# 64 experts on one core: down products dealt out behind the gate-up, and three 192-column products in one accumulator

## What was changed

The gate-up's product of high weights with both parts of x is now two 192-column products into the same 192 columns of PSUM, beside the third; the copy `xlC` and the sum `guC` are gone, and silu and the product read PSUM. The down products of expert e-1 are dealt out one by one behind the k steps of tiles 0 and 1 of expert e, and the splits, loads and stores of the other engines are put in an order that goes with it. The core of the diff:

```diff
-                            mm(PS[0:r, b0 + u, 0:2 * CAP], w_part(par, 0, lo, r),
-                               xT[:, par, k, :, :].rearrange("p t n -> p (t n)"), start=(k == 0), stop=False)
-                            last = mm(PS[0:r, b0 + u, 0:CAP], w_part(par, 1, lo, r), xT[:, par, k, 0, :],
-                                      start=False, stop=(k == KH - 1))
...
+            def down_product(e, par, n):
+
+                m, c, t = n // 6, n // 3 % 2, n % 3
+                pa, pb = ((0, 0), (0, 1), (1, 0))[t]
+                r = MT[m]
+                if n == 0:
+                    pe.wait_ge(s_wdl, 3 * (e + 1))
+                    if not isinstance(e, int) or e > 0:
+                        pe.wait_ge(s_ot, 2 * e)
+                    else:
+                        pe.wait_ge(s_res, NTOK)
+                if n % 6 == 0:
+                    pe.wait_ge(s_alo, 3 * e + m + 1)
+                ins = mm(PS[0:HC, 4 + c, :], actC[0:r, par, pa, m, c * HC:(c + 1) * HC],
+                         w_part(par, pb, WGU + m * H, H, r), start=(m == 0 and t == 0), stop=(m == 2 and t == 2))
+                if m == 2 and t == 2:
+                    ins.then_inc(s_cd, 1)
+
+            def gate_up_tile(e, par, m, back):
+
+                b0, r = cbank(par, m).start, MT[m]
+                if not isinstance(e, int) or e > 0 or m == 2:
+                    pe.wait_ge(s_cac, 3 * e + m - 1)
+                for u in range(2):
+                    for k in range(KH):
+                        if m == 0 and u == 0:
+                            pe.wait_ge(s_wgl, KH * e + k + 1)
+                        lo = k * 2 * M + u * M + m * P
+                        for pa, pb in ((0, 0), (0, 1), (1, 0)):
+                            last = mm(PS[0:r, b0 + u, 0:CAP], w_part(par, pa, lo, r), xT[:, par, k, pb, :],
+                                      start=(k == 0 and pa == pb), stop=(k == KH - 1 and pa == 1))
+                        if u == 1 and k == KH - 1:
+                            last.then_inc(s_cgu, 1)
+                        if back and m < 2:
+                            down_product(e - 1, 1 - par, 9 * m + 4 * u + k)
+                if back and m < 2:
+                    down_product(e - 1, 1 - par, 9 * m + 8)
+
+            def stepC(e, par, back, more):
                 pe.wait_ge(s_xlo, 2 * (e + 1))
...
+                gate_up_tile(e, par, 0, back)
                 if more:
                     turn_x(e + 1, 1 - par)
...
+                gate_up_tile(e, par, 1, back)
+                gate_up_tile(e, par, 2, back)
...
-                def keep_x_lo(m):
-
-                    act.wait_ge(s_cgu, 3 * e + m + 1)
-                    at_least(act, s_cg, 3 * e + m - 2 if not isinstance(e, int) or e > 0 else 0)
-                    nc.scalar.activation(xlC[0:MT[m], m, :, :], PS[0:MT[m], cbank(par, m), CAP:2 * CAP],
-                                         ACT.Copy).then_inc(s_cxlc, 1)
...
+                nc.scalar.activation(suC[0:MT[m], m, :], PS[0:MT[m], cbank(par, m).start, 0:CAP], ACT.Silu).then_inc(s_csu, 1)
...
-                    v.tensor_tensor(guC[0:MT[m], m, :, :], PS[0:MT[m], cbank(par, m), 0:CAP], xlC[0:MT[m], m, :, :],
-                                    ALU.add).then_inc(s_cg, 1)
...
+                v.tensor_tensor(acC[0:MT[m], m, :], PS[0:MT[m], cbank(par, m).start + 1, 0:CAP], suC[0:MT[m], m, :], ALU.mult).then_inc(s_cac, 1)
```

More of the change, by code:

```diff
@@ L233, in build @@
         acC = c_("acC", [P, 3, CAP], F32)
-        guC = c_("guC", [P, 3, 2, CAP], F32)
         c_ = region(hTg_at)
         actC = c_("actC", [P, 2, 2, 3, CAP], F32R)
-        xlC = c_("xlC", [P, 3, 2, CAP], F32)
         ot = c_("ot", [HC, 2, 2, H], F32)
@@ L298, in build @@
         s_xg = [sem(f"expert_rows_loaded{i}") for i in range(2)]
-        s_whi, s_wlo = sem("w_hi"), sem("w_lo")
+        s_wgh, s_wgl = sem("gateup_w_hi"), sem("gateup_w_lo")
+        s_wdh, s_wdl = sem("down_w_hi"), sem("down_w_lo")
         s_tx, s_xhi, s_xlo = sem("x_turned"), sem("xT_hi"), sem("xT_lo")
-        s_cxlc, s_cg = sem("x_lo_part_copied"), sem("expert_gateup_summed")
         s_cgu, s_csu, s_cac = sem("expert_gateup_done"), sem("expert_silu"), sem("expert_product")
@@ L389, in _, with load_gu, load_d @@
             b2_load(1, 1)
-            def load_w(e, par):
-                first_two = isinstance(e, int) and e < 2
-                wait_apart(sp, s_wlo, 0 if first_two else 7 * (e - 2) + KH)
+            def load_gu(e, par):
+                if not isinstance(e, int) or e > 1:
+                    wait_apart(sp, s_wgl, KH * (e - 1))
                 o = par * WE
                 sp.dma_start(raw[:, o:o + WGU], wgu[bass.ds(e, 1)].rearrange("o p n -> (o p) n")).then_inc(s_raw[par], 16)
-                wait_apart(sp, s_wlo, 0 if first_two else 7 * (e - 1))
+            def load_d(e, par):
+                if not isinstance(e, int) or e > 1:
+                    wait_apart(sp, s_wdl, 3 * (e - 1))
+                o = par * WE
                 sp.dma_start(raw[:, o + WGU:o + WGU + 2 * H], wdA[bass.ds(e, 1)].rearrange("o p n -> (o p) n")).then_inc(s_rawd[par], 16)
@@ L414, in _ @@
                     sp.wait_ge(s_over, 1)
-                    load_w(g - 4, g - 4)
+                    load_gu(g - 4, g - 4)
+                    load_d(g - 4, g - 4)
                 if g == 5:
@@ L429, in store_last @@
                 sp.dma_start(last_rows[bass.ds(e, 1), :], ot[HC - 1:HC, par, 1, :]).then_inc(s_last[par], 16)
-            for e in (2, 3):
-                load_w(e, e % 2)
-            store_last(0, 0)
+            load_gu(2, 0)
+            load_gu(3, 1)
+            load_d(2, 0)
             with sp.Fori(0, E // 2 - 2) as it:
                 for p in range(2):
-                    load_w(2 * it + 4 + p, p)
-                    store_last(2 * it + 1 + p, 1 - p)
-            for e in (E - 3, E - 2):
+                    load_gu(2 * it + 4 + p, p)
+                    load_d(2 * it + 3 + p, 1 - p)
+                    store_last(2 * it + p, p)
+            load_d(E - 1, 1)
+            for e in (E - 4, E - 3, E - 2):
                 store_last(e, e % 2)
@@ L561, in add_rows @@
                                             compute_op=ALU.add).then_inc(s_add, 16)
-            for e in range(2):
-                gather_rows(e + 2, e)
-                add_rows(e, e)
+            gather_rows(2, 0)
+            gather_rows(3, 1)
+            add_rows(0, 0)
             with pool.Fori(0, E // 2 - 2) as it:
@@ L567, in _ @@
                     gather_rows(2 * it + 4 + p, p)
-                    add_rows(2 * it + 2 + p, p)
-            add_rows(E - 2, 0)
-            add_rows(E - 1, 1)
+                    add_rows(2 * it + 1 + p, 1 - p)
+            for e in (E - 3, E - 2, E - 1):
+                add_rows(e, e % 2)
             for r in range(8):
@@ L673, in _, with hi_gu, hi_d @@
             stepB(NGRP - 1, 1, False)
-            def hi_w(e, par, k):
+            def hi_gu(e, par, k):
                 lo, n, r = W_CHUNKS[k]
-                if k == KH:
-                    act.wait_ge(s_rawd[par], (e - par) * 16 + 32)
[L680 to L685, removed]
+                if k == 0:
+                    act.wait_ge(s_raw[par], (e - par) * 8 + 16)
+                    if not isinstance(e, int) or e > 1:
+                        act.wait_ge(s_cgu, 3 * (e - 1))
+                nc.scalar.activation(w_part(par, 0, lo, n, r), raw[0:r, par * WE + lo:par * WE + lo + n], ACT.Copy).then_inc(s_wgh, 1)
+            def hi_d(e, par, i):
+                lo, n, r = W_CHUNKS[KH + i]
+                if i == 0:
+                    act.wait_ge(s_rawd[par], (e - par) * 16 + 32)
+                    if not isinstance(e, int) or e > 1:
+                        act.wait_ge(s_cd, 2 * (e - 1))
+                nc.scalar.activation(w_part(par, 0, lo, n, r), raw[0:r, par * WE + lo:par * WE + lo + n], ACT.Copy).then_inc(s_wdh, 1)
             def hi_x(e, par, b_):
@@ L692, in hi_x @@
                                      PS[:, b_, 0:2 * CAP].rearrange("p (k n) -> p k n", k=2), ACT.Copy).then_inc(s_xhi, 1)
-            def stepC(e, par, more):
-                if more:
-                    wait_w(e + 1, 1 - par)
-                    hi_w(e + 1, 1 - par, 0)
-                def keep_x_lo(m):
-                    act.wait_ge(s_cgu, 3 * e + m + 1)
-                    at_least(act, s_cg, 3 * e + m - 2 if not isinstance(e, int) or e > 0 else 0)
-                    nc.scalar.activation(xlC[0:MT[m], m, :, :], PS[0:MT[m], cbank(par, m), CAP:2 * CAP],
-                                         ACT.Copy).then_inc(s_cxlc, 1)
[L705 to L715, removed]
-                if more:
[L717 to L725, removed]
@@ new lines, in silu, with hi_act @@
+            def silu(e, par, m):
+                act.wait_ge(s_cgu, 3 * e + m + 1)
+                if not isinstance(e, int) or e > 0:
+                    act.wait_ge(s_cac, 3 * e + m - 2)
```

(161 more changed lines are left out.)

## The computation

```python
buf = jnp.zeros((E * C, H), x.dtype).at[slot].set(x[tok]).reshape(E, C, H)
g = jnp.einsum('ech,emh->ecm', buf, Wg)
u = jnp.einsum('ech,emh->ecm', buf, Wu)
out = jnp.einsum('ecm,ehm->ech', jax.nn.silu(g) * u, Wd).reshape(E * C, H)
yk = out[slot].reshape(T, K, H)
y = jnp.sum(yk * topk_w[..., None].astype(yk.dtype), axis=1)
```

## Baseline

| | us |
|---|---|
| median of 3 runs | 1201.58 (1199.18 to 1201.92) |
| span of the profiled execution | 1199.7 |
| TensorE matmul busy in the span | 1139.8 |
| VectorE busy | 867.0 |
| ScalarE busy | 735.6 |

### One profiled run, no edit

One profiled execution on the slowest core, in us unless ns is written; L12 is line 12 of the kernel. 1 busy time (PEld: TensorE's weight loads), 2 busy tenths in 40 slices (PEclk: granted clock), 3 DMA queues, 4 the chain that ended last, 5 costly groups with the idle time before them and its releaser, 6 DMA issues.

```text
span 1199.7 us, 25556 instructions
## 1 busy us (share of the span) xinstructions
PE 1139.8 (95%) x7221; PEld 1002.3 (84%) x7222; DVE 867.0 (72%) x1935; ACT 735.6 (61%) x1499; POOL 497.6 (41%) x457
## 2 busy tenths in 40 slices
PE   4999979999999699999999999999999999999992
PEld 4788866999999688889888898888988889888881
DVE  7687754764323288888888888888888888888861
ACT  3222243222211278888888888888888888888851
POOL 4444310007777324444344443444434444344423
PEclk9999989999999899999999999999999999999997
DMA  4453250114435168888788888888888888898838
GB/s 173 149 186 121 88 208 24 54 54 133 133 125 143 50 214 273 256 259 260 242 270 261 255 261 247 271 255 257 260 248 272 257 258 263 246 272 258 258 48 140
DMA packets 70511, 240.03 MB, mean 200 GB/s; under 512 B 13391, under 2 KB 15567, under 8 KB 61582
## 3 DMA queue, kind: packets, MB, share of 16 engines
q1 hardware_dynamic: 38446, 169.60, 42.1%
q0 software_dynamic: 32032, 70.01, 23.3%
HBM read 193.25 MB, written 48.46 MB: 201 GB/s over the span
## 4 chain that ended last, share of the span: by engine, by line
PE 81%; POOL 8%; issue 4%; DVE 2%; DMA 2%; ACT 1%; SPq 0%; POOLq 0%; DVEq 0%; ACTq 0%
PE PS L1535 24%; PE PS L1552 22%; PE PS L1537 11%; POOL slot_token L532 7%; PE PS L1284 5%; PE PS L1286 5%; PE PS L1285 5%; PE PS L1477 4%; PE PS L1431 2%; PE PS L1390 1%; PE PS L1314 1%; PE PS L1341 1%; DMA rows<-x_rows 1%; PE PS L1382 1%; POOL out L577 1%
## 5 line engine op out<-in xcount | busy, mean ns | idle before, releaser
L1535 PE MATMUL PS<-xT,parts 128*128 128x384 f32 (+1 forms) x1536 | 433.4, 353 | 0.0
L1537 PE MATMUL PS<-xT,parts 128*128 128x192 f32 (+1 forms) x1536 | 386.8, 252 | 0.0
L559 POOL DMA_INDIRECT out<-ot,tokc x128 | 186.1, 1454 | 382.7 <-ACT ot L741 349.0
L1190 DVE TENSOR_TENSOR parts<-raw,parts 128x704 fp32r<-128x704 f32 (+2 forms) x448 | 336.8, 797 | 2.1 <-ACT parts L680 0.3
L680 ACT ACTIVATE parts<-raw 128x704 fp32r<-128x704 f32 (+2 forms) x448 | 299.9, 711 | 4.2 <-PE PS L1431 4.2
L1535 PEld LDWEIGHTS PS<-xT,parts 128*128 128x128 f32 (+1 forms) x1536 | 275.1, 179 | 11.3
L1552 PE MATMUL PS<-parts,actC 128*96 128x512 f32 (+1 forms) x1152 | 280.9, 397 | 0.0
L1537 PEld LDWEIGHTS PS<-xT,parts 128*128 128x128 f32 (+1 forms) x1536 | 278.5, 181 | 2.8
L1552 PEld LDWEIGHTS PS<-parts,actC 128*96 128x96 f32 (+1 forms) x1152 | 181.2, 162 | 71.9 <-DVE actC L1232 0.5
L544 POOL DMA_INDIRECT xg<-token_rows,gtok x128 | 134.5, 1051 | 66.7 <-issue 38.4
L532 POOL DMA_INDIRECT slot_token<-tok_id,slot_of x96 | 96.7, 1007 | 138.8 <-DVE slot_of L1111 109.9
(11 more groups left out here) (206 smaller groups left out, 1482.1 us busy)
## 6 DMA issues: line engine op xcount, KB each, us to landing
raw<-wgu SPq DMA_DIRECT2D x64, 1408.0 KB, 6.1
raw<-wdA SPq DMA_DIRECT2D x64, 512.0 KB, 6.6
raw<-wdB SPq DMA_DIRECT2D x64, 192.0 KB, 8.0
xrow<-x_rows SPq DMA_DIRECT2D x8, 1024.0 KB, 6.2
token_rows<-rows SPq DMA_DIRECT2D x4, 1152.0 KB, 12.0
raw<-ctxT SPq DMA_DIRECT2D x4, 1024.0 KB, 10.1
out<-xrow SPq DMA_DIRECT2D x8, 512.0 KB, 2.8
out<-fb POOLq DMA_DIRECT2D x8, 512.0 KB, 12.0
```

The lines of the kernel that those rows point to most:

```text
L559: pool.indirect_dma_start(out, bass.IndirectOffsetOnAxis(ap=tokc[:, par, c:c + 1], axis=0), ot[:, par, c, :], None, bounds_check=T - 1, oo ...
L1190: v.tensor_tensor(w_part(par, 1, lo, n, r), raw[0:r, par * WE + lo:par * WE + lo + n], w_part(par, 0, lo, n, r).bitcast(F32), ALU.subtract ...
L1535: mm(PS[0:r, b0 + u, 0:2 * CAP], w_part(par, 0, lo, r), xT[:, par, k, :, :].rearrange("p t n -> p (t n)"), start=(k == 0), stop=False)
L1537: last = mm(PS[0:r, b0 + u, 0:CAP], w_part(par, 1, lo, r), xT[:, par, k, 0, :], start=False, stop=(k == KH - 1))
```

## A guess before measuring

TensorE, busy 699.97 of 700 us, was taken to bound the expert stage; 0.38 us more per expert, 24 us in 64, plus a few, on the kernel before gave 1230 us, 8 times in 10 between 1202 and 1256.

## Timing with the edit

Change in run time: +4.1%.

The changed kernel takes 1251.07 us (median) against 1200.43 us before; the ratio is 1.0406, 95% interval 1.0386 to 1.0426, so about 49 us more (1200.43 x 0.0406). Of its five executions three took 1246.5 to 1251.1 us; two, the profiled one among them (span 1438.7 us), took 1440.4 and 1443.0 us and are left out of the ratio, so that no trace shows one of the three.

A forecast was written before the change was run, and what follows sets the result against it.

The forecast's parts named there:

- off the path: Expert stage: the removed sums of halves and copies run on VectorE and ScalarE, so removing them takes nothing off TensorE's path.
- a group: Tiles 0 and 1: three short products, two at 0.110 and one at 0.089 us, together 0.309; a down product takes 0.234.
- The term: Gate-up matmuls: tiles 0 and 1 take 4.94 us for 4.58, tile 2 2.14 for 2.12; 0.38 us more per expert.
- the one on waits: Expert stage: matmuls follow each other without a gap, so no wait for the down product is left to hide.
- the few that 1230 had over the 24: Gate-up: a few us beyond the 24, if the short product really needs 0.12 us.
- The range: Whole kernel: 8 times in 10 between 1202 and 1256 us.
- The way to the other side: Gate-up: second same-weight load free, down products absorb loads around them, group 0.27 us, end near 1185; faster by over 0.3%: 0.10.

## Looking back

### Why it was slower, and where the prediction held

The main cause is the pitch (the distance between the starts) of the matmuls: three short products cost more than the long and the short one that they replace. With the three products alone put into the kernel before, and every other product left in its place, the kernel took 1251.43 us against 1200.47: an expert went from 11.53 to 12.34 us with TensorE busy throughout at a granted clock of 1.00, and 64 x 0.81 us is 52. The number of columns that stream is the same; what grew is the number of 128-column weight loads per step, from two to three. A 192-column product takes 0.111 us when a 128-column load stands behind it, which is also the distance of those loads in that run (0.110), and 0.091 with a 96-column one. The number of products alone does not do it: in the narrow tile, whose loads have 96 columns, three products cost 2.18 / 8 = 0.273 us per step where the pair cost 0.265. The Trainium skill, page "TensorE: Matmul & The Clock Gate", section "LDWEIGHTS (loading the stationary operand)", puts a load at its columns divided by 1.2, in ns, which makes an estimate of 107 ns for 128. The 0.111 us here agree with that, and so do two loads that began 0.11 us apart before the change.

Dealing the down products out is worth something. With the products kept as a pair, the down products dealt out and the gathers freed (their index computed earlier and no longer behind a scatter-add), the kernel took 1187.76 us, ratio 0.9888: a lap of 11.23 us for 11.53. That fits a load of a wide tile's weights (0.11 us) that runs under a 512-column product (0.234 us). That kernel leaves out a part of the output, and with it the copies and sums of halves on ScalarE and VectorE, so it prices the matmuls only; whether a complete kernel of this kind is faster was not tried. With three products the same dealing took a lap from 12.34 to 12.03 us.

The rest is order. With the index of the next gather moved ahead and no longer behind a scatter, and the three products kept, the kernel took 1237.73 us (ratio 1.0304), 12 us less than the changed kernel by the ratios (1.0406 - 1.0304). So the 49 us are 32 us of pitch (64 x 0.50), about 5 us at the start of the stage, and about 12 us of gathers that come late. The 5 us are also left in the run of 1237.73 us, whose trace has one wait of 3.1 us for gathered rows at the start, and a lap 1.66 us too long behind it. The 12 us are a difference between kernels, since no trace shows an execution of the changed kernel of about 1250 us; with the wait for the scatter-add alone taken out of the gather's index, the kernel took 1244.92 us (ratio 1.0373), some 4 of the 12 less.

Point by point:

- The prediction said that the work taken from VectorE and ScalarE is off the path. That held: in the undisturbed stretches TensorE is busy without a gap before and after, and VectorE's busy time in the whole program fell from 867.0 to 771.6 us without a gain.
- It said that a short product costs 0.110 us in front of a 128-column load and 0.089 in front of a 96-column one, a group 0.309 plus 0.234. Measured: 0.111, 0.091, and 0.31 for the three, 0.543 with the down product. That held.
- It made 0.38 us per expert of it, 24 us in all. The lap grew by 0.50 us, 32 us in all. The term was a quarter too small: the first group behind the turning takes 0.40 us instead of 0.31, and the narrow tile 2.18 us where it took 2.12 before (2.14 was predicted). With 16 x (0.543 - 0.520) = 0.37 for the other steps, 0.520 being a pair and a down product before, that makes about 0.5.
- The step that failed is the one on waits, which the prediction put at nothing: it let the down products and the turning stay as they were and counted TensorE's matmuls alone. In the changed order the index of a gather stands behind a scatter-add and behind the split of the rows that the gather before it brought, so the second gather of an expert was issued 6.45 us before its rows were turned, where it was 11.75 before; a gather took 5.9 us to land (median, in the run of 1244.92 us). With both cured, one wait for rows was left, at the start, and the kernel took 12 us less. So 1230 was too low by 21 us: these 12, the 8 of pitch that the term lacked, and the 5 at the start, less the few that 1230 had over the 24. The range held 1251 near its upper end, and in part for a reason that it had not named, which is luck.
- The way to the other side, that a second load of the same weights costs nothing and the long products absorb the loads, did not come true: three loads are issued per step, the two of the same weights included, and the three products take 0.31 us and not 0.27.

That matmul busy time is no measure here can be seen in all these runs: between 700 and 900 us it was 200.00 of 200 us before (laps of 11.53 us), and 200.00 too with three products alone (12.34), with three products and freed gathers (12.03) and with the pair and freed gathers (11.23). The Trainium skill, page "Perfetto Trace Analysis", section "Identifying the Most-Contended Engine", says to judge how near TensorE is to its peak by the busy share of the weight loads instead, and by the matmul work done as a share of the peak. Its warning fits these rows. The busy time of the weight loads does not order the four kernels either: it was 176.64, 179.98, 185.20 and 181.61 us of the same 200. The distances between the starts do.

What stays open: two of the five executions of the changed kernel took 1440 us and more, and why it finds these long laps in some executions and not in others was not tried. That the ring (the scatter-add of one expert lands, then the index of a later gather is computed, the gather is issued, and behind it the scatter-add of the next expert) can hold laps of 14 to 17 us is shown by the run with the pair of products and the ring kept, which took 1437.66 us, against 1228.79 us with the same products and the index no longer waiting for the scatter-add.

### What to carry to other kernels

Splitting a wide product into short ones is paid in weight loads: compare the columns that stream with the columns of the next weight, and put a long product in front of a wide load. When work is moved between engines' queues, write down for each gather which instruction computes its index, what stands before that instruction, and how many laps the ring has to go round; a ring of one lap leaves little slack, and its price grows when the path that hid it gets shorter: with the wait for the scatter-add gone from the index, TensorE waited 5.9 us for gathered rows with three products and 35.5 us with the shorter pair. A run that frees a second limit must come before a judgement on the first: the same pair of products looked like a loss of 28 us with late gathers and was a gain of 13 us without them.

### What the runs showed of the hardware

One wait was paid for beyond its own length: in the run with three products and freed gathers, behind 3.1 us without a matmul at the start of the expert stage, TensorE's granted clock (its share of full speed) was 0.50, the 1.2 GHz level, for some 3 us more, and a group of three short products and a down product took 1.01 us instead of 0.543 (starts 441.69 and 442.70). The lap behind the wait was 1.66 us too long. In the long laps of the changed kernel waits come up in almost every lap, and the mean granted clock between 460 and 1160 us is 0.95 there, where it was 1.00 before.

A scatter-add of the same rows did not always take the same time to land: 7.7 us from issue (median, 900 to 1100 us) before, 5.2 with three products and the index no longer waiting for the scatter-add, 7.1 in the long laps of the changed kernel. What sets it was not isolated.
